# A recurrent-attention and gated-MLP block on eight cores: the down projection of the second token half as seven block products instead of eight

**Profile.** One profiled execution on the slowest core, in us unless ns is written; L12 is line 12 of the kernel. 1 busy time (PEld: TensorE's weight loads), 2 busy tenths in 40 slices (PEclk: granted clock), 3 DMA queues, 4 the chain that ended last, 5 costly groups with the idle time before them and its releaser, 6 DMA issues.

```text
span 553.1 us, 8517 instructions; the slowest of 8 cores (545.2 to 553.1 us)
## 1 busy us (share of the span) xinstructions
PE 522.5 (94%) x2784; PEld 248.6 (45%) x2784; DVE 307.3 (56%) x622; ACT 173.3 (31%) x274; POOL 93.3 (17%) x157
## 2 busy tenths in 40 slices
PE   0759999999999899999999999999999999999996
PEld 0444544445444444445554444444444444444442
DVE  4566776666557663765355367666666564122222
ACT  2432455454443330333111344333333331111010
POOL 3224333233222500101000031111111000000000
PEclk9978999999999999999999999999999999999999
DMA  7974999999999974262222355544555300422331
GB/s 182 209 138 63 158 121 143 161 177 157 159 157 177 191 146 134 82 240 80 77 76 78 88 84 88 85 78 76 79 84 90 53 1 2 132 83 90 100 110 58
DMA packets 28075, 62.05 MB, mean 112 GB/s; under 512 B 3135, under 2 KB 3263, under 8 KB 28032
## 3 DMA queue, kind: packets, MB, share of 16 engines
q0 software_dynamic: 18672, 36.19, 43.0%
q1 hardware_dynamic: 9216, 25.17, 14.4%
q10 hardware_dynamic: 144, 0.14, 0.2%
HBM read 89.28 MB, written 8.39 MB: 177 GB/s over the span
## 4 chain that ended last, share of the span: by engine, by line
PE 87%; DMA 7%; DVE 3%; issue 2%; ACT 1%; POOL 0%; DVEq 0%; ACTq 0%; POOLq 0%; SPq 0%
PE bank L334 47%; PE bank L391 30%; DMA xs<-xtm 4%; DMA xr<-xpfm 3%; PE bank L443 2%; PE bank L411 1%; PE bank L425 1%; PE bank L462 1%; PE bank L320 1%; PE bank L327 1%; DVE bst L560 1%; DVE bst L561 1%; PE bank L451 1%; PE bank L497 1%; PE bank L498 0%
## 5 line engine op out<-in xcount | busy, mean ns | idle before, releaser
L391 PE MATMUL bank<-wd,hT 128*128 128x512 bf16 x768 | 169.9, 379 | 0.0
L334 PE MATMUL bank<-xs,S_w 128*128 128x512 f16 x552 | 139.8, 379 | 0.0
L391 PEld LDWEIGHTS bank<-wd,hT 128*128 128x128 bf16 x768 | 74.8, 98 | 88.9
L334 PE MATMUL bank<-xnT,gu 128*128 128x512 f16 x368 | 94.5, 379 | 3.6 <-DVE S_w L529 3.5
L334 PEld LDWEIGHTS bank<-xs,S_w 128*128 128x128 f16 x552 | 52.0, 98 | 60.1
L879 POOL DMA_DIRECT2D gu<-wgu x48 | 26.2, 545 | 260.5 <-PE bank L334 248.2
L790 DVE TENSOR_TENSOR sg_all<-sg_all,bank 128x512 f32<-128x512 f32 x32 | 21.9, 685 | 76.8 <-ACT sg_all L871 76.7
L755 DVE TENSOR_TENSOR bank<-bank,m 128x512 f32<-128x512 f32 x46 | 32.2, 700 | 55.5 <-PE bank L334 55.5
L871 ACT ACTIVATE sg_all<-bank 128x512 f32<-128x512 f32 x32 | 19.1, 596 | 123.8 <-PE bank L391 123.8
L334 PEld LDWEIGHTS bank<-xnT,gu 128*128 128x128 f16 x368 | 34.3, 97 | 44.7 <-issue 6.3
L547 DVE SCALAR_TENSOR_TENSOR hT<-bank,sg_all 128x512 bf16<-128x512 f32 x69 | 46.5, 687 | 6.5 <-PE bank L334 6.1
(11 more groups left out here) (106 smaller groups left out, 450.9 us busy)
## 6 DMA issues: line engine op xcount, KB each, us to landing
gu<-wgu POOLq DMA_DIRECT2D x96, 256.0 KB, 6.3
xs<-xtm SPq DMA_DIRECT2D x16, 512.0 KB, 6.4
xr<-xtm SPq DMA_DIRECT2D x16, 512.0 KB, 3.8
out<-xr SPq DMA_DIRECT2D x32, 256.0 KB, 2.0
wd<-wdt POOLq DMA_DIRECT2D x24, 256.0 KB, 13.3
xr<-xpfm POOLq DMA_DIRECT2D x8, 512.0 KB, 13.9
wa<-wall POOLq DMA_DIRECT2D x1, 388.0 KB, 9.3
con<-cst ACTq DMA_DIRECT2D x1, 139.0 KB, 6.6
```

What stands on the lines that cost most here:

```text
L334: mm = pe.matmul(out=out[:], lhsT=weight(d), rhs=moving(d), start=(start and d == 0), stop=(d == 3), skip_group_check=True)
L391: mm = pe.matmul(out=bank[2 * (i % 2) + dh][:], lhsT=hT[:, hcols(hc, (i % 8) * 128, 128)], rhs=wd[:, hc * 1024 + dh * 512:hc * 1024 + dh * ...
```

**Old kernel.**

| | before |
|---|---|
| median time of 3 runs | 554.27 us (553.74 to 554.46) |
| time of the profiled execution | 554.67 us |
| its span, slowest core (3) | 553.1 us (the eight cores: 545.2 to 553.1) |
| TensorE matmuls (PE) busy | 522.5 us, 94% |
| VectorE (DVE) busy | 307.3 us, 56% |
| ScalarE (ACT) busy | 173.3 us, 31% |
| chain that ended last | PE 87%, DMA 7%, DVE 3% |

**Reference program.**

```python
xn = _layernorm(x, axis=-1)
q, k, v = xn @ Wq, xn @ Wk, xn @ Wv
gates = sigmoid(xn @ Wg + bg)
# S = decay * S + (k*g) outer (v*g);  out_t = q_t . S
s = outs @ Wo + bo
wg, wu, wd = (w.astype(f32) / 127 for w in (w_gate, w_up, w_down))
h = silu(xn @ wg.T) * (xn @ wu.T)          # 3072 wide
g = _silu(h @ wd.T)                        # 1024 wide
x = x + s * g
```

**Patch.** The down projection of tokens 1024 to 2047 is done in four steps (`dwin`) of 256 tokens. In a step, h is a 2x2 array of blocks (two token chunks by two halves of the hidden dimension, 12 blocks of 128 each), and `wd` is one too (two halves of the hidden dimension by two halves of 512 output columns). The four output blocks come from seven products of 12 matmuls. Four of the factors are sums of h blocks (`SD_1` to `SD_4`, made anew in each step) and four are sums of `wd` blocks (`TD_1` to `TD_4`, made once: `TD_1` in place in the upper right quarter of `wd`, the others in buffers of the gate and up stage). VectorE makes all of them, a part within the second half's windows 16 to 46 of 48, the rest behind them. ScalarE copies two products per step as seeds and VectorE adds two PSUM results. `wd` and `hT` become fp16 instead of bf16, and h is stored times 2^-7, which the scale of silu takes back, in both halves. The first half's down stage is otherwise as before.

```diff
--- before.py
+++ after.py
@@ -28,6 +28,7 @@
 NPAIR = NHC // 2
 NCST = 64 + 192 + 4 + NCH + 2
 QS = float(np.float32(1.0 / 127.0))
+HS = 2.0 ** -7
 EPS = 1e-5
 DECAY_MIN, DECAY_MAX = 0.9, 0.999
 
@@ -108,14 +109,17 @@
     for k in range(HCH):
         slots[12 + 3 * k] += [("score", 8 + k), ("mask", 8 + k)]
         slots[14 + 3 * k] += [("recur", 8 + k)]
+    for n in range(6):
+        slots[16 + 4 * n].append(("TD_1", n))
+    slots[40].append(("SD_1", 0))
+    slots[44] += [("SD_2", 0), ("TD_2", 0)]
+    slots[45].append(("TD_2", 1))
+    slots[46].append(("TD_2", 2))
     for pos in range(4 * NPAIR):
         order += [("win", 4 * NPAIR + pos)] + slots[pos]
-    for i in range(HCH):
-        order += [("res_load", 8 + i), ("down_0", 8 + i)]
-        if i > 0:
-            order.append(("final_1", 7 + i))
-        order += [("down_1", 8 + i), ("final_0", 8 + i)]
-    order.append(("final_1", 15))
+    order += [("SD_1", 1), ("SD_2", 1)] + [("TD_2", n) for n in range(3, 6)]
+    for p in range(HCH // 2):
+        order += [("res_load", 8 + 2 * p), ("res_load", 9 + 2 * p), ("dwin", p)]
     return order
 
 
...
-        wd = sb("wd", [128, NHC * 1024], BF16)
-        hT = sb("hT", [128, NHC * NH], BF16)
+        wd = sb("wd", [128, NHC * 1024], F16)
+        hT = sb("hT", [128, NHC * NH], F16)
...
-        xnt = [sb(f"xnt{i}", [128, D], F16) for i in range(2)]
-        xpsq = [sb(f"xpsq{i}", [128, NDC * 128], BF16) for i in range(2)]
+        xnt_all = sb("xnt_all", [128, 2 * D], F16)
+        xpsq_all = sb("xpsq_all", [128, 2 * D], BF16)
...
+        SD = [xnt_all[:], xpsq_all[:].bitcast(F16), kvp[:].bitcast(F16)]
...
+        DORDER = (1, 5, 6, 2, 7, 3, 4)
+        DGROUP = ((0, 0), (1, 1), (0, 1), (1, 0))
+        def dprod(p, m):
+            return 7 * p + DORDER.index(m) + 1
+        def TD(i, d, n=1):
+            if i == 1:
+                return wd[:, d * 1024 + 512:d * 1024 + 1024] if n == 1 else \
+                    bass.AP(wd, d * 1024 + 512, [[NHC * 1024, 128], [1024, n], [1, 512]])
+            if i == 2:
+                return gu[(3 + d // 4) % NGU][:, d % 4 * 512:(d % 4 + n) * 512]
+            if i == 3 or d < 4:
+                c = d if i == 3 else 12 + d
+                return xnT[:, c * 512:(c + n) * 512]
+            return gu[d // 4][:, d % 4 * 512:(d % 4 + n) * 512]
+        def sd_done(p, i):
+            return 4 * p + 2 + i
+        def SD_chunks(i, d, n):
+            if i < 4:
+                return SD[i - 1][:, d * 128:(d + n) * 128]
+            return S_w[d // 8][:, d % 8 * 128:(d % 8 + n) * 128]
+        D_A, D_B, D_D = bank[4:6], bank[0], bank[2]
+        D_WO = [bank[1], bank[3], bank[6], bank[7]]
 
...
+            def dwin(p):
+                hblk = lambda r, c: lambda d: hT[:, hcols(12 * (c - 1) + d, (2 * p + r - 1) * 128, 128)]
+                wblk = lambda r, c: lambda d: wd[:, (12 * (r - 1) + d) * 1024 + (c - 1) * 512:
+                                                 (12 * (r - 1) + d) * 1024 + c * 512]
+                sums = lambda i: lambda d: SD_chunks(i, d, 1)
+                tsum = lambda i: lambda d: TD(i, d)
+                def dproduct(out, h, w, start, d0=0, d1=12):
+                    for d in range(d0, d1):
+                        mm = pe.matmul(out=out[:], lhsT=h(d), rhs=w(d), start=(start and d == 0),
+                                       stop=(d == 11), skip_group_check=True)
+                    return mm
+                def wo_product(n):
+                    r, dh = DGROUP[n]
+                    c = 2 * p + r
+                    if p > 0:
+                        pe.wait_ge(dve_sg, 16 + 4 * (p - 1) + n + 1)
+                    pe.matmul(out=D_WO[n][:], lhsT=outsa[:, c * 128:(c + 1) * 128],
+                              rhs=wo[:, dh * 512:(dh + 1) * 512], start=True, stop=True).then_inc(pe_wo, 1)
+                A = D_A[p % 2]
+                if p == 0:
+                    pe.wait_ge(act_silu, 8 * NPAIR)
+                    pe.wait_ge(dve_state, NCH)
+                elif p >= 2:
+                    pe.wait_ge(act_final, 16 + 4 * (p - 1))
+                dproduct(A, hblk(1, 1), wblk(1, 1), True).then_inc(pe_dprod, 1)
+                if p == 0:
+                    pe.wait_ge(dve_h, 8 * NPAIR)
+                    pe.wait_ge(dve_TD, 6)
+                else:
+                    pe.wait_ge(act_final, 16 + 4 * (p - 1) + 3)
+                pe.wait_ge(dve_SD, sd_done(p, 1))
+                dproduct(D_D, sums(1), tsum(1), True).then_inc(pe_dprod, 1)
+                pe.wait_ge(act_dseed, 2 * p + 1)
+                if p == 0:
+                    pe.wait_ge(dve_TD, 12)
+                pe.wait_ge(dve_SD, sd_done(p, 2))
+                dproduct(A, sums(2), tsum(2), False).then_inc(pe_dprod, 1)
+                dproduct(D_B, hblk(1, 2), wblk(2, 1), False).then_inc(pe_dprod, 1)
+                wo_product(0)
+                pe.wait_ge(dve_dadd, 2 * p + 1)
+                if p == 0:
+                    pe.wait_ge(dve_TD, 15)
+                pe.wait_ge(dve_SD, sd_done(p, 3))
+                dproduct(A, sums(3), tsum(3), False).then_inc(pe_dprod, 1)
+                wo_product(1)
+                pe.wait_ge(dve_SD, sd_done(p, 4))
+                dproduct(D_D, sums(4), wblk(2, 2), False).then_inc(pe_dprod, 1)
+                wo_product(2)
+                pe.wait_ge(dve_dadd, 2 * p + 2)
+                if p == 0:
+                    pe.wait_ge(dve_TD, 18)
+                dproduct(A, hblk(2, 2), tsum(4), False, 0, 6)
+                wo_product(3)
+                dproduct(A, hblk(2, 2), tsum(4), False, 6, 12).then_inc(pe_dprod, 1)
...
-                                       in0=up, scalar=QS, in1=silu, op0=OP.mult,
+                                       in0=up, scalar=QS * HS, in1=silu, op0=OP.mult,
                                        op1=OP.mult).then_inc(dve_h, 1)
+            def h_blk(p, r, c, d, n):
+                return bass.AP(hT, (12 * (c - 1) + d) * NH + (2 * p + r - 1) * 128,
+                               [[NHC * NH, 128], [NH, n], [1, 128]])
+            def wd_blk(r, c, d, n):
+                return bass.AP(wd, (12 * (r - 1) + d) * 1024 + (c - 1) * 512,
+                               [[NHC * 1024, 128], [1024, n], [1, 512]])
+            def SD_1(p, d, n):
+                return v.tensor_tensor(out=SD_chunks(1, d, n), in0=h_blk(p, 2, 1, d, n), in1=h_blk(p, 2, 2, d, n),
+                                       op=OP.add)
+            def SD_2(p, d, n):
+                return v.tensor_tensor(out=SD_chunks(2, d, n), in0=SD_chunks(1, d, n), in1=h_blk(p, 1, 1, d, n),
+                                       op=OP.subtract)
+            def SD_3(p):
+                v.tensor_tensor(out=SD_chunks(3, 0, 12), in0=h_blk(p, 1, 1, 0, 12), in1=h_blk(p, 2, 1, 0, 12),
+                                op=OP.subtract).then_inc(dve_SD, 1)
+            def SD_4(p):
+                v.wait_ge(dve_SD, sd_done(p, 2))
+                v.tensor_tensor(out=SD_chunks(4, 0, 8), in0=h_blk(p, 1, 2, 0, 8), in1=SD_chunks(2, 0, 8),
+                                op=OP.subtract)
+                v.tensor_tensor(out=SD_chunks(4, 8, 4), in0=h_blk(p, 1, 2, 8, 4), in1=SD_chunks(2, 8, 4),
+                                op=OP.subtract).then_inc(dve_SD, 1)
+            def SD_12(p):
+                v.wait_ge(pe_dprod, dprod(p - 1, 5))
+                SD_1(p, 0, 12).then_inc(dve_SD, 1)
+                v.wait_ge(pe_dprod, dprod(p - 1, 6))
+                v.wait_ge(dve_SD, sd_done(p, 1))
+                SD_2(p, 0, 12).then_inc(dve_SD, 1)
+            def SD_34(p):
+                v.wait_ge(pe_dprod, dprod(p - 1, 7))
+                SD_3(p)
+                v.wait_ge(pe_dprod, dprod(p - 1, 3))
+                SD_4(p)
+            def TD_3():
+                v.wait_ge(dve_TD, 12)
+                v.wait_ge(pe_m3, 2 * (2 * NPAIR - 1))
+                for d in (0, 4, 8):
+                    v.tensor_tensor(out=TD(3, d, 4), in0=TD(2, d, 4), in1=wd_blk(1, 1, d, 4),
+                                    op=OP.subtract).then_inc(dve_TD, 1)
+            def TD_4():
+                v.wait_ge(pe_m4, 2 * (2 * NPAIR - 1))
+                for d in (0, 4, 8):
+                    v.tensor_tensor(out=TD(4, d, 4), in0=wd_blk(2, 1, d, 4), in1=TD(2, d, 4),
+                                    op=OP.subtract).then_inc(dve_TD, 1)
+            def add_C12(p):
+                v.wait_ge(act_dseed, 2 * p + 2)
+                v.wait_ge(pe_dprod, dprod(p, 6))
+                v.tensor_tensor(out=D_D[:], in0=D_A[p % 2][:], in1=m5[p % 2][:], op=OP.add).then_inc(dve_dadd, 1)
+            def add_C22(p):
+                v.wait_ge(pe_dprod, dprod(p, 7))
+                v.tensor_tensor(out=m5[p % 2][:], in0=D_A[p % 2][:], in1=m5[p % 2][:],
+                                op=OP.add).then_inc(dve_dadd, 1)
+            def dfinal(p, n):
+                r, dh = DGROUP[n]
+                f, chunk, cols = 16 + 4 * p + n, 8 + 2 * p + r, slice(dh * 512, (dh + 1) * 512)
```

(104 more changed lines are left out.)

**Predicted.** TensorE was taken to bound the second down stage, without idle time. From 554.27 us, 10.4 for the matmuls was taken off and 0.4 for stalls added: 544.3 us, range 543.2 to 546.8.

**Outcome.** Run time went down by 1.7%.

| | before | after |
|---|---|---|
| median time | 554.37 us (4 runs) | 545.40 us (4 runs) |
| ratio after to before | | 0.983 (0.9804 to 0.9856) |
| profiled execution: time, span of the slowest core | 554.67, 553.1 us | 545.02, 543.5 us |
| the eight cores' spans | 545.2 to 553.1 us | 538.1 to 543.5 us |
| PE / VectorE / ScalarE busy | 522.5 / 307.3 / 173.3 us | 511.3 / 340.9 / 178.1 us |

The change makes the kernel 1.7% faster. One of the four runs after (641.8 us, one die at a lower clock) is left out of the ratio; the median of 545.40 us counts it, the other three have 545.02 us, 9.35 us less than before. VectorE has 33.6 us more to do than before, TensorE 11.2 us less. The stages show where the time went. The table has the median of the eight cores, worked out from the starts of matmuls in the two traces; "tail" is from the end of the last matmul to the end of the span.

A forecast was written before the change was run, and what follows sets the result against it.

The forecast's parts named there:

- 48 matmuls fewer: Second down stage: 48 of 384 matmuls go at 0.2163 us each, 10.4 us off the path that sets the end.
- The tight first step: First of four down steps: VectorE's sums and adds end near 477.4 us, TensorE needs them at about 478.1 us.
- 0 to 1 us of stalls: TensorE's waits for sums in the first down step; 0.4 us was added to the forecast time.
- The rival: Sums on 128-element segments or `wd` blocks run at half rate; TensorE stalls about 12 us, 556 to 557 us; slower 0.04.
- The windows: Second half's windows: sums go into VectorE's pauses, with next to no stalls.
- the tail of silu, multiply, add and store: End of the kernel, behind the last matmul: stays as it is, no change in time.

**Why the prediction was right, and where its terms were off.**

**What decided the time.** The prediction said that TensorE alone bounds the second down stage and that 48 matmuls fewer are worth 10.4 us. The second down stage fell from 86.53 to 76.20 us, by 10.33 us. With nothing changed but 48 matmuls left out of the kernel before, the same stage took 76.16 us, 10.37 less, or 0.2160 us for each matmul left out; the prediction's 0.2163 came from dividing the whole stage by its matmuls. The main cause of the gain is therefore shown: the smaller number of matmuls. All that the scheme adds (33.6 us on VectorE, 4.8 us on ScalarE, another order on TensorE) costs the stage 0.04 us and the second half's windows nothing (154.37 us before, 154.38 after). The 0.04 us are not the sums': with all sums taken out the stage was 76.20 us, the same as with them. What they are was not looked for.

The Trainium skill, page "TensorE: Matmul & The Clock Gate", section "Wait — 56ns, not 53.3ns?", gives 215.7 ns from start to start for 512 columns at 2.4 GHz and 426.7 ns at 1.2 GHz. The traces agree: products of 12 start 2.59 us apart in the changed kernel, 216 ns a matmul at a granted clock of 1.00, and behind a wait of TensorE that was provoked with extra sums, at 0.53, two matmuls took 0.86 us.

**Type and scale.** The prediction took for granted that fp16 in place of bf16 costs nothing. The first down stage is the control, because only its types and its scale change: 99.23 us before and after, 379 ns a matmul in both.

**The tight first step.** In the first of the four steps VectorE has to make most sums of h and of the down weight before TensorE comes to the last product. The prediction had VectorE ready 0.7 us ahead of it, and allowed 0 to 1 us of stalls (0.4 in the sum). No stall came: VectorE was done at 476.53 us and the product started at 478.60, 2.07 us later. The reason is that the sums were mis-sized: the three instructions of TD_3 took 3.49 us instead of 4.1, and so did those of TD_4. The step behind it was to scale 0.684 us for 1024 elements up by the number of elements; the fixed part was thereby counted twice. 2048 elements take 1.219 us, and neighbouring sums overlap a little. The margin is measured: with TD_4 made three times (7.2 us more on VectorE) the product that needs it started 4.93 us late, so that 2.3 us were in hand. That is a little more than 2.07 us, since VectorE still had 0.37 us to wait for a product behind TD_4.

**The rival.** The way to the other side (556 to 557 us) was that sums that read pieces of 128 elements, or blocks of `wd`, run at half rate. They don't: 1536 elements in pieces of 128 took 951 ns and 2048 in pieces of 512, from `wd`, 1219 ns, on one line with the 684 ns of 1024 elements in one piece. By the Trainium skill, page "VectorE: DVE Perf Modes", section "The perf-mode tier table (the rule you actually need)", a 16-bit `tensor_tensor` reaches the double rate, with 1224 ns for 2048 elements; the trace agrees, with 1219 ns.

**The windows.** It was forecast that the sums put into the second half's windows go into VectorE's pauses. So they did, and the placement was needed. With them moved behind the last window the windows stayed at 154.38 us, the down stage took 81.75 us instead of 76.20, and the time was 550.18 us (one run).

**Why 545.4 and not 544.3 us.** The forecast was a gain of 10.0 us: 10.4 for the matmuls, less 0.4 for stalls. The three runs that the ratio uses have a median of 545.02 us, a gain of 9.35; 0.4 of the 1.1 us goes with the choice of the median. In the slowest cores of the two profiled executions the gain is 9.65 us: 10.33 from the changed stage, less 0.13 for a longer tail and 0.54 because that stage began later (462.40 us after, 461.86 before). The stalls that were allowed for and did not come made up for most of these two terms, which stood at zero; that the sum came within 0.4 us of this pair is in part luck.

That the tail of silu, multiply, add and store stays as it is was wrong by 0.15 us on the median core: 4.87 us after, 4.72 before. It is also 4.87 us without the sums, and 4.73 us in the kernel before with fewer matmuls, so it comes with the new final stage. The trace puts it between the last silu and the last multiply. The lines of after, then of before:

```profile
538.75 0.60 ACT L1032 ACTIVATE sg_all<-bank 128x512 f32<-128x512 f32 x1 [2.43 <-PE bank L450]
539.59 0.69 DVE L724 TENSOR_TENSOR sg_all<-sg_all,bank 128x512 f32<-128x512 f32 x1 [1.54 <-ACT sg_all L1032]
```

```profile
549.24 0.69 DVE L790 TENSOR_TENSOR sg_all<-sg_all,bank 128x512 f32<-128x512 f32 x1 [4.00 <-ACT sg_all L871]
```

The multiply starts 0.24 us behind the end of the silu now and 0.10 us before (548.54 + 0.60 = 549.14). In the code it now waits for three semaphores instead of one; that this is the reason was not tried alone. The other term, what lies ahead of the changed stage, differs between executions of the same code by more than 0.54 us: the start-up took 48.79 us (median of cores) in the trace of before and 51.26 us in that of the kernel before with fewer matmuls, whose start-up code is the same, and the windows of the first half took 154.45 to 158.77 us on single cores. What makes them differ stays open. In each of these traces the core that reached its windows first had the highest granted clock from 30 to 52 us: 1.00 with 45.99 us before, 0.92 with 49.14 us after, 0.84 with 49.32 us with fewer matmuls. The remaining few tenths are within the spread of single runs (544.5 to 545.8 us) and are not settled.

**What to carry to other kernels.**

Where a stage is bound by TensorE without gaps, matmuls left out are worth their distance from start to start (0.216 us here at 512 columns). VectorE may do more microseconds of work for it than TensorE saves (here 33.6 for 10.3), if each sum is done before the product that needs it. Find the one step where VectorE is tight, here the first, and move its sums into the pauses of the stage ahead; here that was worth 5.5 us. Scale an instruction's duration by its slope and fixed part, from two sizes, and not in proportion.

**What the runs showed of the hardware that was not expected.**

A wait of TensorE of some microseconds can cost more than itself. Where extra sums made TensorE wait 4.77 us in the second down stage, the granted clock had fallen to 0.51 before the wait was over, and the next 13 matmuls took 5.08 us instead of 2.81. Where sums moved out of the windows made it wait 3.70 us, the clock was still 1.00 in the wait and fell behind it: 12 matmuls took 4.27 us, where 2.59 is the usual distance from one product of 12 to the next, at a granted clock of 0.60 over that stretch and 1.00 behind it. There it cost almost nothing, since the product behind had to wait for its sums until then anyway. In the changed kernel itself TensorE has no such wait, and its granted clock is 1.00 through the whole stage.
